# Small attention work given to ScalarE and GpSimd, expert outputs weighted and scattered to their tokens, gates as tanh in the last sequence

## What was changed

- VectorE no longer reads the turned maxima and the turned outputs from the ring. ScalarE does (`spread_maxima`, `take_outputs`), and GpSimd does the rest of the split (`split_maxima`) and the normalisation (`normalise`). The reciprocal of the sums and the maxima of the two halves stay on VectorE. The ring's fills are now released through two semaphores (`s_free`, `e_free`). The maxima of a group are turned one step later (step 9 of 16, before 8).
- The slots are zeroed in sequence 0, the tokens scattered in sequence 1 (one scatter a step), and a table with the destination row and weight of each slot is scattered in sequence 2 (two a step).
- VectorE weights each expert tile by a value for each slot, and GpSimd scatters the tile to its tokens (`token_y`); the gathers and the multiplications after the experts are gone. Eight plain loads bring the two contributions back.
- The gate x * sigmoid(x) becomes (x + x * tanh(x / 2)) / 2: one Tanh on ScalarE, and a product and a sum on GpSimd, instead of Exp on ScalarE, an addition and a reciprocal on VectorE, and a product on GpSimd. The factor 1/2 goes into the ones column beside the values (2.0) and into the bias. The combination and the gates are spread over steps 4 to 39 of the last sequence; before, the gates began at step 40.

The diff, cut to its core (the removed bodies on GpSimd and VectorE are in the kernel above):

```diff
-                                         1.0).then_inc(pool_set, 1)
+                                         2.0).then_inc(pool_set, 1)
...
+        slot_home = nc.dram_tensor("slot_home", (NT * P, 2), I32, kind="Internal").ap()
+        token_y = nc.dram_tensor("token_y", ((2 * T + NT) * P, D), F32, kind="Internal").ap()
...
-            for b in range(B):
-                sp.wait_ge(ffn_ready, b + 1)
-                sp.dma_start(xn3[:, b * KT:(b + 1) * KT], x_rows[:, b * KT:(b + 1) * KT]).then_inc(x_again, 16)
...
+            def load_again(b):
+                sp.wait_ge(ffn_ready, b + 1)
+                sp.dma_start(xn3[:, b * KT:(b + 1) * KT], x_rows[:, b * KT:(b + 1) * KT]).then_inc(x_again[b], 16)
...
+            sp.wait_ge(homes_scattered, 16 * 2 * T)
+            sp.dma_start(slot_homes[:], slot_home.rearrange("(n p) c -> p n c", p=P)).then_inc(homes_in, 16)
...
+            for place, done in enumerate(slot_out_done):
+                sp.wait_ge(done, 16 * len(range(place, MT, PLACES)))
+            for b in range(B):
+                for c, dst in enumerate((xn2_3, second3)):
+                    first = (c * T + b * KT) * P
+                    sp.dma_start(dst[:, b * KT:(b + 1) * KT],
+                                 token_y[first:first + L].rearrange("(t p) d -> p t d", p=P)).then_inc(token_in[b], 16)
...
-            pool.wait_ge(slots_ready, 1)
...
+            def zero_slots():
+                pool.dma_start(slot_x.rearrange("(p r) d -> p (r d)", p=P).rearrange("p (n c) -> p n c", c=KT * D),
+                               picked[:].unsqueeze(1).broadcast_to([P, NT // KT, KT * D])).then_inc(slots_zeroed, 16)
+                pool.dma_start(slot_home.rearrange("(n p) c -> p n c", p=P),
+                               homes[:, 4 * T:].rearrange("p (n c) -> p n c", c=2)).then_inc(homes_set, 16)
+            def scatter(i):
+                if i == 0:
+                    pool.wait_ge(slots_ready, 1)
+                    pool.wait_ge(norm2_ready, B)
+                    pool.wait_ge(slots_zeroed, 16)
+                t, c = divmod(i, 2)
+                nc.gpsimd.indirect_dma_start(
+                    slot_x, bass.IndirectOffsetOnAxis(ap=slot_ids[:, c, t:t + 1], axis=0),
+                    xn2[:, t * D:(t + 1) * D], None).then_inc(scattered, 16)
+            def scatter_home(i):
+                if i == 0:
+                    pool.wait_ge(homes_set, 16)
+                t, c = divmod(i, 2)
+                nc.gpsimd.indirect_dma_start(
+                    slot_home, bass.IndirectOffsetOnAxis(ap=slot_ids[:, c, t:t + 1], axis=0),
+                    home[:, c, t, :], None).then_inc(homes_scattered, 16)
+            def split_maxima(group, reads):
+                pool.wait_ge(e_free, reads)
+                nc.gpsimd.tensor_tensor(neg_max[:], neg_max[:], max_parts[:, 0, :], ALU.subtract).then_inc(max_step, 1)
+                pool.wait_ge(max_step, 2 * group + 1)
+                nc.gpsimd.tensor_copy(max_parts[:, 1, :], neg_max[:]).then_inc(max_step, 1)
+                pool.wait_ge(max_step, 2 * group + 2)
+                nc.gpsimd.tensor_tensor(max_parts[:, 2, :], neg_max[:], max_parts[:, 1, :], ALU.subtract).then_inc(parts_ready, 1)
+            def normalise(nth):
+                pool.wait_ge(recip_ready, nth + 1)
+                (b, hg), half = divmod(nth // 2, HG), nth % 2
+                n = KT // 2
+                tiles = slice(half * n, (half + 1) * n)
+                dst = attn[:, b * KT + tiles.start:b * KT + tiles.stop, hg * GH * HD:(hg + 1) * GH * HD]
+                nc.gpsimd.tensor_tensor(dst.rearrange("p t (h c) -> p t h c", c=HD), out_cols[:, tiles, :, 0:HD],
+                                        recip[:, tiles].broadcast_to([P, n, GH, HD]), ALU.mult).then_inc(attn_ready, 1)
+            def attention_step(b, n, plan, last=False):
+                at = n % STEPS
+                hg, j = divmod(at, GSTEPS)
+                if output_at(at - 1, b == 0 and n == 1):
+                    normalise(2 * ((b + n // STEPS) * HG + hg) + j // KT - 1)
+                if maxima_at(at, last):
+                    split_maxima(b * HG + hg + 1, act_read(b, plan, plan.at[n, "maxima"]))
+            split_maxima(0, 1)
+            for n in steps_of(False):
+                attention_step(0, n, routing_plan)
+                if n == GSTEPS + KT:
+                    zero_slots()
+            for n in steps_of(False):
+                attention_step(1, n, middle_plan)
+                scatter(n - 1)
+            for n in steps_of(False):
+                attention_step(2, n, middle_plan)
+                for i in (2 * n - 2, 2 * n - 1):
+                    if i < 2 * T:
+                        scatter_home(i)
+            pool.wait_ge(homes_in, 16)
+            for n in range(MT):
+                pool.wait_ge(y_weighed, n + 1)
+                nc.gpsimd.indirect_dma_start(
+                    token_y, bass.IndirectOffsetOnAxis(ap=slot_homes[:, n, 0:1], axis=0),
+                    slot_out[:, n % PLACES], None).then_inc(slot_out_done[n % PLACES], 16)
+            def of_batch(a, b):
+                return a[:, b * L:(b + 1) * L]
+            def add_second(b):
+                pool.wait_ge(token_in[b], 16 * 2)
+                nc.gpsimd.tensor_tensor(of_batch(xn2, b), of_batch(xn2, b), of_batch(second, b), ALU.add).then_inc(ffn_step, 1)
+            def add_input(b):
+                pool.wait_ge(ffn_step, b + 1)
+                nc.gpsimd.tensor_tensor(of_batch(xn2, b), of_batch(xn2, b), of_batch(xn, b), ALU.add).then_inc(ffn_ready, 1)
+            def gate_product(b):
+                pool.wait_ge(gate_tanh, 2 * b + 2)
+                nc.gpsimd.tensor_tensor(of_batch(gate_e, b), of_batch(gate_e, b), of_batch(xn2, b), ALU.mult).then_inc(addend_step, 1)
+            def gate_sum(b):
+                pool.wait_ge(addend_step, 3 * b + 1)
+                nc.gpsimd.tensor_tensor(of_batch(xn2, b), of_batch(xn2, b), of_batch(gate_e, b), ALU.add).then_inc(addend_step, 1)
+            def bias_product(b):
+                pool.wait_ge(addend_step, 3 * b + 2)
                 if b:
                     pool.wait_ge(addend_ready, b)
                 nc.gpsimd.tensor_tensor(picked[:].rearrange("p (t d) -> p t d", d=D), xn2_3[:, b * KT:(b + 1) * KT],
                                         bout_bc[:].unsqueeze(1).broadcast_to(wide), ALU.mult).then_inc(addend_step, 1)
-                pool.wait_ge(addend_step, n + 2 + b)
-                nc.gpsimd.tensor_tensor(xn[:, mine], xn[:, mine], picked[:], ALU.add).then_inc(addend_ready, 1)
+            def add_x(b):
+                pool.wait_ge(addend_step, 3 * b + 3)
+                pool.wait_ge(x_again[b], 16)
+                nc.gpsimd.tensor_tensor(of_batch(xn, b), of_batch(xn, b), picked[:], ALU.add).then_inc(addend_ready, 1)
+            for n in steps_of(True):
+                attention_step(MOE_AT, n, last_plan, last=True)
+                b, at = divmod(n - COMBINE_AT, COMBINE_STEPS)
+                if 0 <= b < B:
+                    if at == 0:
+                        add_second(b)
+                    elif at == 1:
+                        add_input(b)
+                    elif at == GATES_AFTER + 2:
+                        gate_product(b)
+                    elif at == GATES_AFTER + 3:
+                        gate_sum(b)
+                    elif at == GATES_AFTER + 4:
+                        bias_product(b)
+                    elif at == GATES_AFTER + 5:
+                        add_x(b)
...
+            nc.scalar.activation(bout_bc[:], bout_bc[:], ACT.Identity, scale=0.5)
...
+            def spread_maxima(b, plan, k, group, bank):
+                act.wait_ge(s_ps, b * BATCH_FILLS + k + 1)
+                if not (isinstance(group, int) and group == 0):
+                    act.wait_ge(parts_ready, group)
+                    act.wait_ge(max_out, 16 * group)
+                nc.scalar.activation(neg_max[:], ps[0:GH * KT, bank, 0:P], ACT.Identity, scale=-1.0)
+                nc.scalar.activation(max_parts[:, 0, :], ps[0:GH * KT, bank, 0:P], ACT.Identity, scale=-1.0).then_inc(e_free, 1)
+            def take_outputs(b, k, nth, half):
+                act.wait_ge(s_ps, b * BATCH_FILLS + k + 1)
+                if not (isinstance(nth, int) and nth < 2):
+                    act.wait_ge(attn_ready, nth - 1)
+                o = ps[:, score_bank(k), :].rearrange("p (t h c) -> p t h c", t=KT // 2, h=GH)
+                nc.scalar.activation(out_cols[:, half * (KT // 2):(half + 1) * (KT // 2)], o[:, :, :, 0:VW],
+                                     ACT.Identity).then_inc(e_free, 1)
...
+                if (n, "output") in plan.at:
+                    take_outputs(b, plan.at[n, "output"], 2 * (owner * HG + hg) + half - 1, 1 - half)
+                if (n, "maxima") in plan.at:
+                    spread_maxima(b, plan, plan.at[n, "maxima"], b * HG + hg + 1, score_bank(plan.at[n, "maxima"]))
```

(129 more changed lines are left out.)

359 lines of the change are left out of this document (165 added, 194 removed).

## What the kernel has to compute

```python
x = L0_attn_x                                   # (4, 1024, 128)
xn = layernorm(x)
# attention: 16 heads of 8, a linear distance bias (ALiBi), softmax over 1024 keys
scores = q @ k.T / sqrt(8) + slope[h] * -abs(i - j)
s = softmax(scores) @ v @ Wout + bout
# mixture of 8 experts on layernorm(xn) * gamma + beta, two experts for each token
w, idx = top_k(softmax(xn2 @ gate_w), 2);  w = w / sum(w)
h = gelu(xn2 @ w1[e] + b1[e])                   # 128 -> 512
f = sum over the two experts of w * (h @ w2[e] + b2[e]) + xn
x = x + s * silu(f)
```

## Where the time went without the edit

| | value |
|---|---|
| median of 3 runs | 991.63 us (991.45 to 992.31) |
| the profiled execution's own time | 993.4 us |
| its span in the trace | 991.7 us |
| PE busy (TensorE matmul) | 892.3 us, 90% |
| DVE busy (VectorE) | 863.6 us, 87% |
| ACT busy (ScalarE) | 643.5 us, 65% |
| POOL busy (GpSimd) | 270.9 us, 27% |
| mean granted TensorE clock | 0.952 of full speed |
| chain that ended last, by engine | PE 43%, DVE 35%, POOL 10%, issue 7%, DMA 3% |

### Its profile

One profiled execution on the slowest core, in us unless ns is written; L12 is line 12 of the kernel. 1 busy time (PEld: TensorE's weight loads), 2 busy tenths in 40 slices (PEclk: granted clock), 3 DMA queues, 4 the chain that ended last, 5 costly groups with the idle time before them and its releaser, 6 DMA issues.

```text
span 991.7 us, 24207 instructions
## 1 busy us (share of the span) xinstructions
PE 892.3 (90%) x9354; PEld 457.8 (46%) x9355; DVE 863.6 (87%) x1696; ACT 643.5 (65%) x924; POOL 270.9 (27%) x274
## 2 busy tenths in 40 slices
PE   3789698899989999999999999989999998999986
PEld 2564333343424333343433334359999972433333
DVE  7989989999999999999999999984444459999994
ACT  6730067767667777777777776765555566777964
POOL 5660000000004774000000000002222237787682
PEclk9875589999999999999999999999999999999988
DMA  8699500312238541312303031102222241111311
GB/s 205 215 320 288 101 3 4 59 24 39 50 105 284 132 109 42 59 30 33 62 4 60 4 59 32 32 23 65 64 66 66 64 102 38 45 41 33 105 43 44
DMA packets 55521, 78.25 MB, mean 79 GB/s; under 512 B 9409, under 2 KB 33766, under 8 KB 55190
## 3 DMA queue, kind: packets, MB, share of 16 engines
q1 hardware_dynamic: 46776, 55.00, 23.6%
q0 software_dynamic: 8304, 21.64, 6.8%
q10 hardware_dynamic: 346, 0.28, 0.1%
HBM read 44.38 MB, written 32.51 MB: 78 GB/s over the span
## 4 chain that ended last, share of the span: by engine, by line
PE 43%; DVE 35%; POOL 10%; issue 7%; DMA 3%; ACT 0%; SPq 0%; ACTq 0%; DVEq 0%; POOLq 0%
DVE half_max L907 24%; PE ps L1252 13%; PE ps L1183 9%; PE ps L1352 7%; PE ps L1361 6%; POOL xn L585 3%; POOL picked L585 3%; DVE xn L751 2%; PE ps L1231 2%; DVE half_max L917 1%; PE ps L1192 1%; DVE stats L737 1%; DMA picked<-slot_y,slot_ids 1%; POOL xn L595 1%; POOL xn L597 1%
## 5 line engine op out<-in xcount | busy, mean ns | idle before, releaser
L668 ACT ACTIVATE work<-ps 128x1024 f32<-128x1024 f32 x512 | 496.4, 1024 | 251.1 <-PE ps L1214 154.9
L907 DVE TENSOR_REDUCE half_max<-ps 128x1 f32<-128x512 f32 x948 | 594.5, 682 | 18.4 <-PE ps L1192 4.8
L1183 PE MATMUL ps<-kf,qf 60*128 60x512 bf16 (+4 forms) x1392 | 263.2, 313 | 42.4 <-DVE half_max L907 31.7
L1252 PE MATMUL ps<-work,vg 128*32 128x512 f32 x2048 | 275.5, 610 | 0.8 <-ACT work L668 0.8
L1183 PEld LDWEIGHTS ps<-kf,qf 60*128 60x128 bf16 x1392 | 73.0, 94 | 307.7 <-DVE half_max L907 295.9
L1205 PE MATMUL ps<-qf,kf 63*128 63x512 bf16 (+4 forms) x1536 | 176.9, 308 | 3.0 <-ACT work L668 2.1
L570 POOL DMA_DIRECT2D slot_y<-slot_out x71 | 38.3, 540 | 384.2 <-DVE slot_out L1085 384.1
L710 ACT ACTIVATE work<-ps,bias_cols 128x128 f32<-128x128 f32 x284 | 81.1, 368 | 64.0 <-PE ps L1352 64.0
L1214 PE MATMUL ps<-ahead_sb,diag 64*128 64x64 f16 x1536 | 83.2, 190 | 0.0
L1085 DVE TENSOR_TENSOR slot_out<-ps,b_bc 128x128 f32<-128x128 f32 x71 | 20.7, 291 | 67.5 <-PE ps L1361 67.5
L1352 PE MATMUL ps<-work 128*128 128x128 f32 x568 | 77.1, 280 | 0.3 <-DVE work L1072 0.3
(11 more groups left out here) (157 smaller groups left out, 755.7 us busy)
## 6 DMA issues: line engine op xcount, KB each, us to landing
qf<-q_dram SPq DMA_DIRECT2D x64, 192.0 KB, 5.5
kf<-k_dram SPq DMA_DIRECT2D x32, 192.0 KB, 6.6
slot_x<-picked POOLq DMA_DIRECT2D x1, 4608.0 KB, 15.5
slot_in<-slot_x SPq DMA_DIRECT2D x71, 64.0 KB, 1.8
slot_y<-slot_out POOLq DMA_DIRECT2D x71, 64.0 KB, 1.8
xn<-in_L_attn_x SPq DMA_DIRECT2D x8, 512.0 KB, 5.8
vg<-v_dram SPq DMA_DIRECT2D x16, 236.0 KB, 7.0
v_dram<-work POOLq DMA_DIRECT2D x3, 944.0 KB, 8.7
```

The lines of the kernel that those rows point to most:

```text
L668: nc.scalar.activation(probs[:, at % SLOTS, 2 * pair:2 * pair + 2, :].rearrange("p h q -> p (h q)"), ps[:, 2 * pair:2 * pair + 2, :].rearr ...
L907: reduce(half_max[:, hg % 2, qt * GH + h, half:half + 1], ps[:, bank, :], AX.X, ALU.max).then_inc(s_free, 1)
L1183: i = mm(bank[:, a - first:z - first], qf[rows, hg, pair, BEFORE if past else AFTER, qt * P:(qt + 1) * P], kf[rows, hg, pair, a:z], start= ...
L1252: i = mm(ps[32 * h:32 * h + 32, O_BANK, :], vg[:, hg, col:col + 32], probs[:, at % SLOTS, h, :], start=kt == 0, stop=kt == KT - 1)
```

## Measured

Change in run time: -1.4%.

The changed kernel takes 978.23 us as median of 4 runs (976.06 to 979.61), the kernel before beside it 991.54 us. The ratio is 0.986, with a 95% interval of 0.9843 to 0.9877: it is faster by 13.3 us. The profiled executions lie at the two ends of this, with spans of 991.7 us before and 974.2 us after, so stages taken from the traces add up to some 17 us.

A forecast was written before the change was run, and what follows sets the result against it. VectorE was taken to set the pace of the long attention stretch, with TensorE close behind and pacing the experts. Gains of 16 + 5 + 7 less 2 make 26 us, so 965.5 us, from 950 to 985.

The forecast's parts named there:

- The forecast had 7 us here: Last sequence from step 40: VectorE loses reciprocals and additions, mostly off the path except the hole at 947 to 957 us; 7 us.
- forecast 5 us: Last sequence before step 40: taking the same small work off VectorE saves about 5 us.
- forecast 16 us: Long attention stretch: VectorE loses about 27 us of copies, products and small maxima steps; some 60% is realised, 16 us.
- the next bound: Long attention stretch: TensorE, busy 421.7 of 450 us, comes close behind VectorE, busy 436.5, which sets the pace.
- 33 us to give in 530: Long attention stretch: TensorE can give back its idle share of 6.3%, 33 us of 530.
- ScalarE and GpSimd had room: Long attention stretch: ScalarE, busy 330 of 450 us, has room for the reads, and GpSimd for the rest.
- The forecast's case against the change: Attention: late ScalarE ring reads and slower GpSimd steps, 1 us stall at each of 48 reads, 1,005 us; slower: chance 0.10.
- forecast +2 us: Experts, paced by TensorE: one more VectorE operation a tile and a scatter for a store cost 0 to 3 us, taken as 2.

## Review

### Why the prediction was right in direction and twice too large

The forecast was 965.5 us (950 to 985), a gain of 26 us; the kernel took 978.2 us, a gain of 13.3 us. The range held it, but only just half of the forecast gain came. Below, a half group is 8 steps, from one copy of the accumulated outputs on ScalarE to the next; every second one also turns the maxima of a group.

**The largest part of the gain, and its main cause, is the end of the last sequence, where the gates' addition and reciprocal left VectorE.** Its last 24 steps or so fell from 64.44 to 56.12 us, 8.3 us in the trace. With only that VectorE work cut to one column in the kernel before, and the exponentials, GpSimd's products and their late start unchanged, these stretches took 57.05 us and the kernel ran at 0.9909 of the time before (0.989 to 0.9928), 8.9 us less. TensorE's waits in the kernel before, from 945 to 962 us (what it waited for: us, times, longest), show it:

```profile
PE ps L1271 <- DVE w_sb L979: 4.6, 1, 4.6
```

and its granted clock over the half group was 0.89; after the change it is 1.00 there. The forecast had 7 us here, for a hole of 10 us from 947 us on, in which TensorE worked 5.3 us while VectorE took a gate, and for the lower clock behind it; that was right and slightly small. The rest of the change added about 1 us: 57.05 to 56.12 us; which part of it did was not tested.

**The last sequence before step 40: forecast 5 us, measured 5.2 us (90.37 to 85.14), but for another reason.** 4.3 us of it lie in the first half group. There, in the kernel before, GpSimd multiplied beside VectorE's small steps on the maxima. VectorE's groups from 827 to 853 us:

```profile
L942 DVE CAST max_parts<-neg_max 32x128 bf16<-32x128 f32 x1 | 1.5, 1539 | 0.0
L944 DVE TENSOR_TENSOR max_parts<-neg_max,max_parts 32x128 bf16<-32x128 f32 x1 | 1.4, 1390 | 0.0
```

These two take 204 and 270 ns in the other sequences. The first ran from 834.57 to 836.11 us beside a product of GpSimd from 834.14 to 836.04, the second from 836.64 to 838.03 beside one from 836.00 to 837.89: both ended just after the product. The half group took 25.96 us, at a granted clock of 0.93, where 22.21 is usual for one with maxima; the two steps account for 2.5 us of that, and the rest is not settled between the waits that follow and the clock. With the small work put back on VectorE in the changed kernel no product ran beside these steps, they took 205 and 268 ns, and the half group took only 22.01 us. So the gain came with the products that are no longer made on GpSimd at that time, and not with the small steps leaving VectorE. The Trainium skill, "SBUF — State Buffer", section "SBUF: two separate sides", says that GpSimd and a VectorE operation in a two-port mode, or with two inputs in SBUF, take one pair of ports in turn, each for a whole instruction; the subtraction of 1390 ns, which has two such inputs and ended 0.14 us after the product, agrees with it.

**The long attention stretch: forecast 16 us for taking small work off VectorE, measured 6.8 us over 20 of the 24 half groups, and this is the step that failed.** From the first copy of the outputs to the experts, with the stall told below taken out by filling the table in rows, the gain was 8.6 us (507.51 to 498.95). The step took the recorded durations of the small steps, 27 us, and let 60% of them come off the time, as TensorE was held to be the next bound. It failed in three places.

- The relief was overrated. The durations of the small steps sum to 27 us in 530, but VectorE's busy time in two half groups fell from 41.94 to 40.26 us, which is 20 us for twelve groups of two, because an instruction's recorded time overlaps the next one's: a row maximum has a mean of 683 ns, and four in a row take 2.48 us, 620 ns each. The Trainium skill, "Perfetto Trace Analysis", section "Optimizing Scalar/DVE Operations", says that the last part of a recorded instruction overlaps the next one; the 683 against 620 ns agree. The windows of a half group with maxima and of one without, before:

```profile
549.99:572.20 22.21, 20.67 (x269) 9.09 (x267) 21.60 (x42) 16.02 (x18) 0.00 (x0) 1.00 0.02 5
572.20:593.20 21.00, 20.27 (x224) 7.20 (x222) 20.34 (x36) 16.08 (x19) 0.00 (x0) 1.00 0.39 70
```

  and after (start:end, length, busy PE, PEld, DVE, ACT, POOL; granted clock, DMA share, GB/s):

```profile
547.24:568.88 21.64, 20.46 (x269) 8.99 (x267) 20.37 (x35) 16.70 (x21) 16.62 (x20) 1.00 0.06 6
568.88:589.81 20.93, 20.26 (x224) 7.10 (x222) 19.89 (x34) 16.38 (x20) 5.66 (x7) 1.00 0.47 71
```

- Of the 1.68 us by which VectorE's busy time fell in two half groups, 1.04 us became idle time of VectorE, and 0.64 us came off the time. The clearest case is the copy of the turned outputs. It ran in a gap that VectorE has in any case. VectorE's timeline in the kernel before, around that copy:

```profile
573.70 1.28 DVE L907 TENSOR_REDUCE half_max<-ps 128x1 f32<-128x512 f32 x2
575.25 0.31 DVE L950 COPY out_cols<-ps 128x144 f32<-128x144 f32 x1 [0.27 <-PE ps L1231]
575.63 1.29 DVE L907 TENSOR_REDUCE half_max<-ps 128x1 f32<-128x512 f32 x2
```

  and in the kernel after:

```profile
569.17 2.48 DVE L1096 TENSOR_REDUCE half_max<-ps 128x1 f32<-128x512 f32 x4
572.31 1.29 DVE L1096 TENSOR_REDUCE half_max<-ps 128x1 f32<-128x512 f32 x2 [0.65 <-PE ps L1354]
```

  In both, 0.65 us lie between the end of one row maximum and the start of the next (574.98 to 575.63, 571.66 to 572.31 by the starts and overlapping lengths), with or without the copy. The program's order offers a reason, which is argued and not shown: scores come in pairs, the turned output takes the third bank of the ring of three PSUM banks in which TensorE leaves its results for VectorE, so the second bank of the next pair is the one that VectorE has just read, and it can start again only when TensorE has filled it. With three of the four transposes left out the gap stayed at 0.52 us, which fits this better than a TensorE that is late with its turning. A fourth bank, which would settle it, wasn't tried: all eight banks are in use.
- The bound behind it was misread. The forecast took TensorE, busy 93.7%, for the next bound, with 33 us to give in 530. With the row maxima of the changed kernel taken over half of the columns it ran in 923.1 us, and TensorE did in 18.74 us a half group that stands as 20.26 us busy of 20.93 otherwise. So VectorE's row maxima, for which TensorE waits before it can fill a bank of the ring again, set the pace of the changed kernel. The kernel before was not run with short maxima; its half groups are within 0.6 us of these, and TensorE's weight loads wait for the maxima as long (9.9 us in one without maxima, 9.8 after). How much of the pace is the length of the maxima and how much the number of banks was not separated. The Trainium skill, "Perfetto Trace Analysis", section "Identifying the Most-Contended Engine", calls the busy share of matmuls a poor measure of how near TensorE is to its limit, and gives as the reason that pipelined instructions look smaller in the trace. This case agrees that it is a poor measure, but the other way round: the record is larger, 20.26 us for work that takes 18.74.

That ScalarE and GpSimd had room was right: with most of their handed work cut to one column or one head the half groups kept their 21.65 and 20.93 us. The forecast's case against the change, a stall of 1 us at each of 48 reads of the ring by ScalarE, didn't come; its 1,005 us doesn't follow from its own terms either, as 48 us on 965.5 make 1,013.5. Of what was gained in a half group with maxima, 0.57 us, about 0.2 us came without any relief: with the small work back on VectorE, but the maxima still turned one step later and VectorE's small steps in another order, it took 22.02 us.

**Not foreseen: a stall of about 4 us in the first sequence.** The forecast had no term for the first sequence. The change fills a table of 9216 slots, 8 bytes each, by separate pieces. The store of the maxima issued at 203.50 us took 10.2 us to land, TensorE waited 3.3 us for them at the next head group, and that half group took 27.08 us in place of 23.14. With the fill in rows of 576 bytes the store's wait was 1.1 us, the half group 22.39 us, and the kernel ran at 0.9773 of the time before (0.9738 to 0.9808) against 0.986. By the traces this half group accounts for 4.7 us.

**The experts: forecast +2 us, measured +1.0 us in these two traces, which doesn't tell a cost from none.** The stretch took 168.51 us before and 169.48 after, but 170.44 us in the kernel before with only its gates cut, where its code is the same. The additional product and the scatter cost nothing that can be seen in the loop: TensorE is busy 142.7 of 150 us, before 143.7.

The sum by the traces: -1.7, +3.9, -6.8, +1.0, -5.2 and -8.3 make -17.1 us; the medians differ by 13.3 us, and the runs of the changed kernel spread over 3.5 us, so about 4 us of this sum are not settled to a stage. Of the 1.7 us of the start, where the forecast had no term, nothing was tested; with only the fill of the table changed, late in that stretch, it took 193.97 us against 195.17.

### What to carry to other kernels

Work taken from the engine that sets the pace is worth only what lies outside that engine's own gaps: find, for each instruction to be moved, what released the next one, and if a handshake with another engine ends at the same time with and without it, it is free already. Sum busy times of windows, which count overlap once, not means times counts. The busy share of matmuls isn't TensorE's need; the waits of its weight loads name the suspect, and a run with the suspect's instructions made much shorter decides. When small data are moved in pieces of 8 bytes, look at whose DMA is issued next.

### What the runs showed of the hardware

- 9216 writes of 8 bytes to DRAM, issued by GpSimd behind 4.6 MB of zeros, delayed a 24 KB store on SyncE's queue to 10.2 us; the same bytes in 128 rows of 576 left it at 1.1 us. The fill itself landed after 33.3 us in pieces and after 14.6 us in rows, behind the same zeros. The Trainium skill, "DMA: Bandwidth & Descriptors", section "Specifications", says that in transfers under 512 bytes the DMA engine reads, modifies and writes back; the trace doesn't show which part of the delay that is.
- VectorE steps of 204 and 270 ns took 1539 and 1390 ns beside GpSimd's products of 1.9 us, while row maxima, which read PSUM alone, kept their 682 ns. In a second kernel with the same code there they took 1.75 and 1.39 us.
- A row maximum over every second of 512 columns took 419 ns against 683 ns.
- The gates' Tanh stood between exponentials without a table load: the changed kernel has three in all, none of them in the last sequence once it runs, and its Tanh of 128x512 took 623 ns. The Trainium skill, "ScalarE: Activation LUTs", section "Table sets: the hidden batching unit", lists exp and tanh in one set; the trace agrees.
